# Counting 56 of 196 tiles of node degrees on GpSimd's vectors during the layer normalisation

**Profile.** The page is one execution under the profiler, slowest core; times in us unless marked ns, Lnnn a source line. Parts: engine busy times, 40 slices in busy tenths (PEclk is TensorE's granted clock), DMA queues, the critical chain, the costliest instruction groups (busy, mean ns, idle before and its releaser), DMA issues.

```text
span 1761.7 us, 24384 instructions
## 1 busy us (share of the span) xinstructions
PE 1311.4 (74%) x5698; PEld 767.8 (44%) x5698; DVE 1247.6 (71%) x4734; ACT 1146.8 (65%) x1968; POOL 1205.1 (68%) x1017
## 2 busy tenths in 40 slices
PE   3566666448989899998999887767766777778660
PEld 1122222105555555553444444434433667667660
DVE  6899999977856444546778564545546999999960
ACT  4799999998967676776777665555555444444430
POOL 7666667834888888677676016656763688888887
PEclk9999655558989999999999999999999898999995
DMA  8899999974569999988666699999998456655653
GB/s 276 301 364 357 353 356 345 320 260 104 104 144 337 337 351 344 325 318 256 203 206 200 256 415 392 404 406 405 404 404 338 90 90 96 94 90 89 96 62 32
DMA packets 196649, 454.69 MB, mean 258 GB/s; under 512 B 44930, under 2 KB 96788, under 8 KB 190280
## 3 DMA queue, kind: packets, MB, share of 16 engines
q1 hardware_dynamic: 118802, 398.96, 61.3%
q0 software_dynamic: 75712, 53.26, 20.4%
q10 hardware_dynamic: 2016, 1.18, 0.2%
HBM read 285.58 MB, written 167.72 MB: 257 GB/s over the span
## 4 chain that ended last, share of the span: by engine, by line
DMA 26%; PE 21%; DVE 19%; issue 5%; ACT 3%; POOL 3%; SPq 1%; ACTq 0%; DVEq 0%; POOLq 0%
DMA work<-y_feature_major 10%; PE psum L1234 9%; DMA out_dram<-big 8%; DMA rows<-out_dram 7%; PE psum L1122 5%; PE psum L1079 3%; PE psum L1071 3%; POOL out_dram L1379 3%; DVE m_st L1413 2%; DVE work L1460 2%; DVE rows L1460 2%; DVE work L1447 2%; DVE rows L1447 2%; DVE work L1409 2%; DMA work<-in_dst_dram 1%
## 5 line engine op out<-in xcount | busy, mean ns | idle before, releaser
L217 POOL DMA_INDIRECT out_dram<-big,places x196 | 306.0, 1561 | 107.8 <-issue 92.0
L1379 POOL DMA_INDIRECT out_dram<-big,places x196 | 313.4, 1599 | 70.3 <-issue 60.2
L1367 POOL DMA_INDIRECT big<-out_dram,dst_i x196 | 199.0, 1015 | 211.8 <-issue 180.5
L1554 PE MATMUL psum<-work,w 128*128 128x512 f32 x392 | 199.0, 632 | 91.5 <-ACT work L1496 91.4
L557 POOL DMA_INDIRECT big<-in_x_dram,src_i x196 | 189.8, 969 | 87.8 <-issue 57.4
L814 POOL DMA_INDIRECT norm<-inv_sqrt_degree,src_i x196 | 185.0, 944 | 71.3 <-issue 71.3
L1388 DVE TENSOR_SCALAR work<-work,cols 128x1024 f32<-128x1024 f32 x98 | 75.3, 768 | 183.0 <-ACT work L1504 182.7
L1122 PE MATMUL psum<-work,w 128*128 128x512 f32 x392 | 186.0, 598 | 0.0
L1496 ACT ACTIVATE work<-work,bn_t,bn_s 128x1024 f32<-128x1024 f32 x66 | 81.8, 1240 | 151.5 <-DMA work<-y_feature_major 150.4
L1234 PE MATMUL psum<-work,w 128*128 128x512 f32 x392 | 170.7, 598 | 8.2 <-ACT work L1224 8.2
L689 ACT ACTIVATE big<-big,n_nm,n_rs 128x128 f32<-128x128 f32 x400 | 156.3, 484 | 0.3 <-DVE n_nm L606 0.3
(11 more groups left out here) (204 smaller groups left out, 2872.6 us busy)
## 6 DMA issues: line engine op xcount, KB each, us to landing
work<-y_feature_major SPq DMA_DIRECT2D x132, 512.0 KB, 6.3
rows<-out_dram SPq DMA_DIRECT2D x98, 512.0 KB, 6.3
rows<-in_x_dram SPq DMA_DIRECT2D x98, 512.0 KB, 12.4
out_dram<-big SPq DMA_DIRECT2D x73, 528.0 KB, 13.8
y_feature_major<-work SPq DMA_DIRECT2D x66, 512.0 KB, 5.4
big<-in_x_dram SPq DMA_DIRECT2D x50, 512.0 KB, 8.0
n_x<-in_x_dram SPq DMA_DIRECT2D x48, 512.0 KB, 8.1
out_dram<-big SPq DMA_DIRECT2D x24, 1024.0 KB, 5.9
```

The source lines that it names most:

```text
L217: pool.indirect_dma_start(out=table[:, :], out_offset=bass.IndirectOffsetOnAxis(ap=dest[:, t:t + 1], axis=0), in_=flat(msgs)[:, t * D:(t + ...
L1367: pool.indirect_dma_start(out=edge_rows[:, g * J + j, :], out_offset=None, in_=out[:, :], in_offset=bass.IndirectOffsetOnAxis(ap=dst_i[:, ...
L1379: pool.indirect_dma_start(out=out[:, :], out_offset=bass.IndirectOffsetOnAxis(ap=dest[:, n:n + 1], axis=0), in_=edge_rows[:, n, :], in_off ...
L1554: m = nc.tensor.matmul(psum[u % 2][:, h * BANK:(h + 1) * BANK], w2[:, :], feats[u % 2][:, h * BANK:(h + 1) * BANK], start=True, stop=True)
```

**Starting point.**

| what | us |
|---|---|
| median of 3 runs | 1760.37 (1757.84 to 1763.92) |
| the profiled execution: its time | 1763.48 |
| the profiled execution: its span | 1761.7 |
| PE, DVE, ACT, POOL busy in the span | 1311.4, 1247.6, 1146.8, 1205.1 |

**Computes.**

```python
h = relu(layernorm(x))
agg = segment_sum(h[src] + relu(edge_attr @ We + be), dst)
z = relu(batchnorm(((1 + epsilon) * h + agg) @ W1 + b1))
x = x + relu(batchnorm(z @ W2 + b2))

h = relu(layernorm(x))
deg = segment_sum(ones_like(src), src)          # counted here, tile by tile
dis = where(deg > 0, rsqrt(deg), 0)
agg = segment_sum((dis[src] * dis[dst])[:, None] * h[dst], src)
out = x + agg @ W.T + b
```

**Modification.** The first 56 tiles are counted in the first stage. From group 6 to group 33 of the normalisation GpSimd, after its four gathers of a group, makes the step and the one-hot vector of two tiles; TensorE multiplies them after the next group's edge features, into the PSUM banks that go on being accumulated in the rounds. A ring of four buffers ties GpSimd to TensorE. VectorE splits the keys in the first stage rather than at the start of the second. The other 140 tiles are counted in rounds 10 to 23: two groups of seven in rounds 10 to 15, one in rounds 16 to 23. The PSUM buffers of the second stage trade places accordingly.

```diff
+        POOLED, POOL_FIRST, POOL_EACH = 56, 6, 2
+        half_f = [t[:, :] for t in ring("half_f", 2, [P, NTILE])]
+        deg_p = [psum[h][:, 0:CW] for h in range(HALVES)]
+        def pooled(g):
+            lo = POOL_EACH * (g - POOL_FIRST)
+            return range(lo, lo + POOL_EACH) if 0 <= lo < POOLED else range(0)
+        def count(t, hot, step):
+            for h in range(HALVES):
+                m = nc.tensor.matmul(deg_p[h], hot[:, h * P:(h + 1) * P], step, start=(t == 0), stop=(t == LIVE - 1))
+            m.then_inc(a_used, 1)
...
+                hot_e = ring("e_hot", 4, [P, RW // 2], f32, scope); step_e = ring("e_step", 4, [P, CW // 2], f32, scope)
+                hot_e, step_e = ([t[:, :].bitcast(f16) for t in some] for some in (hot_e, step_e))
...
+                        for t in pooled(g):
+                            pool.wait_ge(a_half, 5)
+                            wait(pool, a_used, t - len(hot_e) + 1)
+                            pool.tensor_scalar(step_e[t % len(hot_e)], iota_f[:, 0:CW], half_f[1][:, t:t + 1], -0.5, ALU.is_lt, ALU.add).then_inc(pool_hot, 1)
+                            pool.tensor_scalar(hot_e[t % len(hot_e)], iota_f[:, 0:RW], half_f[0][:, t:t + 1], 2.0, ALU.is_equal, ALU.mult).then_inc(pool_hot, 1)
...
+                            split_keys(dve)
...
                         features(k)
+                        for t in pooled(k - 1):
+                            pe.wait_ge(pool_hot, 2 * (t + 1))
+                            count(t, hot_e[t % len(hot_e)], step_e[t % len(hot_e)])
...
-            deg_p = psum[3][:, :]
-            tot_p = [psum[0], psum[1]]
+            tot_p = [psum[2], psum[3]]
+            brief = [psum[h][:, BANK:2 * BANK] for h in range(2)]
...
+            ROUNDS = (2, 2, 2, 2, 2, 2, 1, 1, 1, 1, 1, 1, 1, 1)
+            assert sum(ROUNDS) == NS - POOLED // G1
             def counted(g):
-                done = CHUNKS * (g - PLACED)
-                return range(min(done, NS), min(done + CHUNKS, NS))
-            COUNTED = PLACED + -(-NS // CHUNKS)
+                done = POOLED // G1 + sum(ROUNDS[0:g - PLACED])
+                return range(done, done + sum(ROUNDS[g - PLACED:g - PLACED + 1]))
+            COUNTED = PLACED + len(ROUNDS)
```

More of the change, by code:

```diff
@@ L69, in preln_gin_then_gcn @@
     EARLY, PLACED, FIRST_AT, SPACING = 3, 10, 10, 3
-    CHUNKS = 2
     NWIN, HT = LIVE // WT, LIVE // 2
@@ L183, in preln_gin_then_gcn @@
         psum = [ctx.enter_context(nc.psum_tensor(f"psum{n}", [P, 2 * BANK], f32)) for n in range(4)]
-        pool_go = sem("pool_go"); dve_go = sem("dve_go"); a_iota = sem("a_iota")
+        a_used = sem("a_used"); a_half = sem("a_half"); pool_hot = sem("pool_hot"); pool_go = sem("pool_go"); dve_go = sem("dve_go"); a_iota = sem("a_iota")
         tile_turned = sem("tile_turned"); tile_max = sem("tile_max"); tile_row = sem("tile_row")
@@ L198, in preln_gin_then_gcn @@
         assert NB <= P and 2 * EARLY <= PLACED < LASTS
+        POOLED, POOL_FIRST, POOL_EACH = 56, 6, 2
+        half_f = [t[:, :] for t in ring("half_f", 2, [P, NTILE])]
+        deg_p = [psum[h][:, 0:CW] for h in range(HALVES)]
+        assert POOLED % G1 == 0 and POOLED % POOL_EACH == 0
         def members(g):
@@ L353, in preln_gin_then_gcn @@
             ends_i, held_i = setup_only(NB, i32), setup_only(NWIN, i32)[0:1, :]
+            key_i, half_i = setup_only(NTILE, i32), [setup_only(NTILE, i32) for v in range(2)]
             def sync_setup(sp):
@@ L439, in vector_setup, with split_keys @@
                     dve.tensor_copy(flat(k), flat(i)).then_inc(turned, 1)
+            def split_keys(dve):
+                dve.tensor_copy(key_i, flat(src_k)).then_inc(a_half, 1)
+                dve.wait_ge(a_half, 1)
+                dve.tensor_scalar(half_i[0], key_i, RW - 1, None, ALU.bitwise_and).then_inc(a_half, 1)
+                dve.tensor_scalar(half_i[1], key_i, RB, None, ALU.logical_shift_right).then_inc(a_half, 1)
+                dve.wait_ge(a_half, 3)
+                dve.tensor_copy(half_f[0], half_i[0]).then_inc(a_half, 1)
+                dve.tensor_scalar(half_f[1], half_i[1], 0.5, None, ALU.add).then_inc(a_half, 1)
             def vector_weights(dve):
@@ L503, in load @@
                             sp.wait_ge(placed, 2)
+                            sp.wait_ge(a_half, 5)
                             sp.wait_ge(sized, 6)
@@ L856, in preln_gin_then_gcn @@
         w_min = sem("w_min"); w_turned = sem("w_turned"); w_step = sem("w_step")
-        a_hot = sem("a_hot"); a_step = sem("a_step"); a_half_step = sem("a_half_step"); a_used = sem("a_used"); a_deg = sem("a_deg"); a_rt = sem("a_rt")
-        a_dis = sem("a_dis"); a_half = sem("a_half"); a_clear = sem("a_clear"); a_turned = sem("a_turned"); a_out = sem("a_out"); a_copied = sem("a_copied")
+        a_hot = sem("a_hot"); a_step = sem("a_step"); a_half_step = sem("a_half_step"); a_deg = sem("a_deg"); a_rt = sem("a_rt")
+        a_dis = sem("a_dis"); a_clear = sem("a_clear"); a_turned = sem("a_turned"); a_out = sem("a_out"); a_copied = sem("a_copied")
         p1_tp = sem("p1_tp"); p1_hT = sem("p1_hT"); p1_y = sem("p1_y"); p1_bn = sem("p1_bn"); p1_fold = sem("p1_fold")
@@ L881, in scatter_and_first_pass @@
             least = scratch(NWIN, home="work"); floor = scratch(1, home="work")
-            key_i, half_i = scratch(NTILE, i32, "work"), [scratch(NTILE, i32, "work") for v in range(2)]
-            half_f = [scratch(NTILE, home="work") for v in range(2)]
             inv, root = zb
@@ L901, in halved @@
             def halved(t):
-                return sum(by_vector(n % G1) for n in range(t + 1))
+                return sum(by_vector(n % G1) for n in range(POOLED, t + 1))
+            ROUNDS = (2, 2, 2, 2, 2, 2, 1, 1, 1, 1, 1, 1, 1, 1)
+            assert sum(ROUNDS) == NS - POOLED // G1
             def counted(g):
-                done = CHUNKS * (g - PLACED)
-                return range(min(done, NS), min(done + CHUNKS, NS))
-            COUNTED = PLACED + -(-NS // CHUNKS)
+                done = POOLED // G1 + sum(ROUNDS[0:g - PLACED])
+                return range(done, done + sum(ROUNDS[g - PLACED:g - PLACED + 1]))
+            COUNTED = PLACED + len(ROUNDS)
             ROOTS_AT = 1
@@ L965, in vector_program @@
             def vector_program(dve):
[L966 to L975, removed]
                 def one_hots(g):
@@ L1011, in vector_program @@
                 dve.memset(inv[:, CFULL * RW:(CFULL + 1) * RW], 0.0).then_inc(a_clear, 1)
-                split_keys()
                 for n in counted(PLACED):
@@ L1024, in vector_program @@
                         dve.wait_ge(w_turned, 1)
-                        dve.tensor_reduce(floor[0:NWIN], psum[2][0:NWIN, 0:P], mybir.AxisListType.X, ALU.min).then_inc(w_min, 1)
+                        dve.tensor_reduce(floor[0:NWIN], brief[0][0:NWIN, 0:P], mybir.AxisListType.X, ALU.min).then_inc(w_min, 1)
                         dve.wait_ge(w_min, 2)
@@ L1029, in vector_program @@
                         dve.wait_ge(w_turned, 2)
-                        dve.tensor_reduce(latest[0:NB], psum[2][0:NB, P:P + NWIN], mybir.AxisListType.X, ALU.max).then_inc(w_step, 1)
+                        dve.tensor_reduce(latest[0:NB], brief[0][0:NB, P:P + NWIN], mybir.AxisListType.X, ALU.max).then_inc(w_step, 1)
                     if g == PLACED + 2:
                         dve.wait_ge(w_turned, 3)
-                        dve.tensor_scalar(need_1[:, :], psum[2][0:1, BANK:BANK + NB], 1.0, None, ALU.max).then_inc(w_step, 1)
+                        dve.tensor_scalar(need_1[:, :], brief[1][0:1, 0:NB], 1.0, None, ALU.max).then_inc(w_step, 1)
                         dve.wait_ge(w_step, 3)
@@ L1038, in vector_program @@
                         dve.wait_ge(top_turned, 1)
-                        dve.tensor_reduce(peak[:, :], psum[2][0:NG, 2 * P:3 * P], mybir.AxisListType.X, ALU.max).then_inc(top_max, 1)
+                        dve.tensor_reduce(peak[:, :], brief[0][0:NG, 2 * P:3 * P], mybir.AxisListType.X, ALU.max).then_inc(top_max, 1)
                     if g == PLACED + 4:
                         dve.wait_ge(top_turned, 2)
-                        dve.tensor_copy(row[0][:, :], psum[2][0:1, BANK + P:BANK + P + NG]).then_inc(top_row, 1)
+                        dve.tensor_copy(row[0][:, :], brief[1][0:1, P:P + NG]).then_inc(top_row, 1)
                         dve.wait_ge(top_row, 1)
@@ L1064, in counts @@
                         t = G1 * g + j
-                        pe.wait_ge(a_hot, t + 1)
+                        pe.wait_ge(a_hot, t + 1 - POOLED)
                         if by_vector(j):
@@ L1068, in counts @@
                         else:
[L1069 to L1073, removed]
+                            pe.wait_ge(a_step, t + 1 - POOLED - halved(t))
+                        count(t, hot_r[t % (2 * G1)], step_c[t % (2 * G1)])
                 def turn(k):
@@ L1082, in tensor_program @@
                 pe.wait_ge(w_min, 1)
```

(20 more changed lines are left out.)

**Outcome.** Run time went up by 5.2%.

The changed kernel takes 1853.35 us (1850.04 to 1854.96) against 1760.88 us: 1.052 times the time before, 95% interval 1.0503 to 1.0537. It is 92 us slower. The profiled execution has a span of 1851.6 us, 89.9 us more than before.

What follows compares the result with a forecast made beforehand. The prediction took the merging rounds to hold back the first pass: 12 us saved, about 2 lost under the scatter, about 10 handed on, less 2 for key split and disturbance, gave 1752 us, between 1739 and 1773.

Steps and rivals of the forecast that it cites:

- the price of the vectors: Normalisation: two tiles add four GpSimd operations a group, priced by the 512-element cast (0.603 us) at some 1.9 us.
- GpSimd just keeps up: Normalisation: 5.6 us of gathers plus some 1.9 us of new operations fit the nearly 8 us of a group.
- allowed the scatter 2 us: First pass: starting 12 us earlier, it loses perhaps 2 by lying more under GpSimd's scatter, handing on about 10.
- The rounds were on the path before: Merging rounds: the first pass starts only when they end, so their savings count until it meets another limit.
- TensorE has room: Normalisation: TensorE can take the added counts of two tiles a group; no separate cost was given.
- The gain of the rounds: Rounds 16 to 23: seven tiles instead of fourteen make eight rounds take 39 us, 12 less; about 10 handed on.
- The 51.2 us: Rounds 16 to 23 before the change: taken from the chain, 446.39 to 497.56 us, as 6.4 us each.
- the estimated 4.9 us: Lighter rounds 16 to 23: VectorE's estimated time a round, with comparisons kept and half as many one-hots.
- the 4.2 us worked out for ScalarE: Lighter rounds 16 to 23: six steps of 0.526 us and a 1.0 us copy a round.
- The feared way to the other side: Normalisation: GpSimd's operations hold up VectorE by half of 1.9 us in 28 groups, 27 us, giving 1776 us; slower: 0.23.

Runs made afterwards that it cites:

- narrow vectors: Changed kernel with GpSimd's two vector operations per tile writing 8 columns instead of 398 and 256; 1787.8 us, 1.0147 times the time before.
- no counts: Changed kernel without TensorE's counts of the 56 tiles in the normalisation, GpSimd waiting only for its own earlier vectors; 1837.18 us beside 1763.13.
- one tile a group: Changed kernel with one tile a group in 42 groups instead of two in 28; rounds 10 to 17 count two groups of seven; 1799.74 us, 1.0215 times.
- vectors late: Kernel before, whole, plus 56 pairs of the vector operations, results unused, between GpSimd's last gather and first scatter; 1855.47 us beside 1760.95.
- lighter rounds alone: Changed kernel without GpSimd's vectors and TensorE's counts in the normalisation, 56 tiles left out of the degrees; 1744.39 us, 0.9905 of the time before.

**Why the prediction was wrong.**

The prediction was 1752 us, 8 less than before, within 1739 to 1773; the kernel took 1853.35 us.

**The main cause.** GpSimd is one queue: gathers, then the scatter of the messages. The change puts 112 vector operations of 159.1 us among the gathers. The last gather ended 153.8 us later. About 44 us of that were taken up by waits that the scatter had before and no longer had (196 issues took 413.6 us before, 369.7 us after), so the scatter ended 109.8 us later, at 814.0 instead of 704.2 us. The first pass waits, block by block, for what the scatter has landed; before, it had about 21 us to spare (it ended 94.3 us behind the scatter, now 73.4). So it ended 88.9 us later, and the span grew by 89.9 us. What shows it: with the kernel before left whole, and only 56 such pairs of operations run between its last gather and its first scatter, the time was 1855.47 us (one run) against 1760.95, though its normalisation and its rounds ended only 18 us later. In the changed kernel and five variants (narrow vectors, no counts, one tile a group, vectors late, lighter rounds alone) the first pass ended 70.7 to 74.6 us after the scatter, while the end of the rounds moved between 488.8 and 578.4 us.

**The step that failed: the price of the vectors.** The prediction took a conversion of 512 elements (0.603 us) as the price and came to 1.9 us for a group's four operations (their 1308 columns at that rate would be 1.54 us); they cost 5.68 us. It said that GpSimd just keeps up; with the gathers a group now cost it 10.6 us (the step vectors of two groups in a row start at 150.22 and 160.85 us), against the nearly 8 of a group before, and VectorE waited 76.8 us for gathered rows. The normalisation ended 89.4 us later. Measured by itself, the same form took 1.641 us on 398 columns while VectorE had nothing to do: 0.3 us and 3.4 ns a column ((1641 - 722) / 270), where a copy of as many columns took 0.517 us. A copy or a conversion is no price for arithmetic on this engine. The Trainium skill (GPSIMD Engine Reference, "Engine selection") calls operations with one input roughly line-rate on GpSimd. The copy here (0.517 us for 398 columns) does not speak against that; the arithmetic with one input, at 1.2 to 1.6 us for as many columns, does, and the measurement decides.

**The step that was missing: what stands behind in the queue.** The prediction weighed GpSimd's work against the length of a group, and allowed the scatter 2 us, for a first pass lying more under it. But before, GpSimd ran ahead: its gathers ended at 290.3 us, 103 us before the normalisation, and the scatter began. What it could take without cost was the scatter's 44 us of waits and the first pass's 21 us, and the 44 us only as long as the normalisation kept its time: the scatter's one long wait, 47.2 us until 417.6 us, was for the normalised table. With 24.9 us of GpSimd operations ahead of the gathers, gathers and normalisation both ended 27 us later, that wait stayed at 46.9 us, and the kernel took 1786.08 us beside 1763.13. The kernel with one tile a group shows this apart: its normalisation ended 21.7 us later and its rounds 4.6 us later, and still it took 1799.74 us, 1.0215 times the time before, as its scatter ended 57.8 us later. The rounds were on the path before, as the prediction said; in the changed kernel they were not. Even so they are not innocent: by themselves, with a first pass of 286.3 us behind them, they would have put its end at 864.7 us, 66 us late (an estimate). Nor is the late normalisation: with it alone, the wait for the table would have ended near 507 us (417.6 + 89.4, an estimate), only some 17 us before GpSimd got there through its queue (524.5 us). All these delays come from the same operations; the queue's was the longest.

**TensorE has room: true, but the ring is a tie.** With vectors of eight columns, GpSimd waited 64.6 us for TensorE to give buffers back, and the kernel took 1787.8 us, 1.0147 times the time before. The engine had time (busy for 24.9 and 29.2 of 60 us in two stretches of the changed kernel); it comes to the counts in its own order, and GpSimd lost its lead. The vectors there took 1.4 us a group, less than the 1.9 us predicted, and still the kernel was slower than before: with this tie, the right price alone would not have saved the change. At full width ring and counts cost 16 us (1837.18 us without them).

**The gain of the rounds was undersized.** Predicted were 12 us, 10 of them lasting. Eight lighter rounds took 32.0 us instead of 56.8, because VectorE did not limit them at the estimated 4.9 us; a round took 4.0 us, near the 4.2 us worked out for ScalarE. The 51.2 us that the prediction took for the eight rounds before ran from a sum of TensorE to a comparison of VectorE, not from one place of a round to the same place eight rounds on; ScalarE's copies are 7.1 us apart, near the 7.3 us of work that it had worked out for ScalarE, which did not fit into its 6.4 us. Alone, the lighter rounds brought the kernel to 1744.39 us, 0.9905 of the time before (0.988 to 0.9929): 23.4 us in the rounds, of which 17.9 were left at the end of the first pass. The rest, 5.5 us where 2 were allowed, went to the wait for the scatter, 73.8 us behind which the first pass ended.

**The feared way to the other side was real, and not the cause.** The prediction's rival was that GpSimd's operations hold up VectorE by 0.95 us a group, half a microsecond for a tile. That is about what they do: with 56 pairs behind the gathers, some 42 ran before the normalisation ended, 18.0 us late, 0.43 us each. With one tile a group 42 pairs cost 21.7 us, VectorE busy for 59.2 of 60 us. Not every operation was stretched: with the pairs running without a break, statistics kept their 277 ns (273), the multiply-add went from 360 to 565 ns, the large operation on two tensors from 692 to 931. The Trainium skill (SBUF — State Buffer, "Who interferes with whom") says that VectorE contends with GpSimd when it reads two SBUF tensors, against a GpSimd operation that reads SBUF, or when it runs in a two-port mode, and not with one input outside such a mode. The statistics and the large operation on two tensors agree; for the multiply-add it depends on its mode, which no row here shows. Of the small operations on two tensors one kept its time (173 to 168 ns), and with one tile a group so did the large one (695 to 692 ns); whether GpSimd was at work on a vector at those moments is not shown. In the changed kernel VectorE waited 76.8 us for gathers, so this was not what set its time.

What stays open: whether a deeper ring or vectors placed behind the scatter would keep part of the gain; neither was tried. How much of the 25 us with eight columns is the ring's and how much the 39.9 us of vectors was not separated either.

**What to carry to other kernels.**

Before giving work to an engine that looks a quarter idle, ask what stands behind that work in its queue and which other stage waits for that: its slack is the wait at the far end of the queue (here 44 + 21 us), not its idle share where the work is put, and it shrinks when the new work also delays what that wait was for. Price an operation by a row of the same operation on the same engine; a copy misled by a factor of three. And a short ring between two engines gives away the lead of the one that ran ahead.

**What the runs showed of the hardware.**

GpSimd's tensor-scalar operation on 128 partitions took 1.21 us for 398 columns with one operation and a constant, 1.28 us with a column as the scalar, and 1.64 us with two operations, nearly the same in 32 bits (1.63 us); two operations took 0.36 us for 8 columns; its copy of 398 columns took 0.52 us. VectorE made the same step vector in 0.36 us before (128x398, 16 bits). And while GpSimd ran such operations without a break, some of VectorE's took longer than while it issued the scatter (692 to 931 ns, 360 to 565 ns), and others did not (277 and 273 ns).
